# Residual copied into the projection's PSUM bank, and layer-norm statistics read from PSUM, in a four-layer cross-attention network

### Which function is being tuned?

```python
# L0: heads of 16, norm after the residual; top-2 of 8 experts
x = ln(x + attn(x, x, causal));  x = ln(x + attn(x, ctx));  x = ln(x + moe(x))
# L1: norm first, 8-bit fake quantisation in both attentions, GEGLU
x = x + attn_q(ln(x), ln(x));  x = x + attn_q(ln(x), ctx)
x = x + (a * gelu(g)) @ w2 + b2          # a, g = split(ln(x) @ w1 + b1)
# L2: heads of 64, causal
x = x + attn(ln(x), ln(ctx), causal)
# L3: heads of 16
x = x + attn(ln(x), causal);  x = x + attn(ln(x), ctx);  x = x + gelu(ln(x) @ w1 + b1) @ w2 + b2
# attn(...) ends in  o @ wo + bo
```

### What was edited?

The accumulator of every output projection moves from the ring to the first `attn_out` bank, which is now also called `X`. A step `bits` has TensorE write that bank once with a matmul that starts an accumulation; a step `seed` then copies `xb` over it (ScalarE, in one layer VectorE), and the projection accumulates on top with no start of its own. The add of the projection to `xb` is gone. `bn_stats` reads the bank; where `x` is needed later as a residual, ScalarE copies it out of the bank after the statistics, and the normalisation and the next `xb` wait for that copy. Where the residual is replaced by the norm, the normalisation reads the bank itself. In the two plain cross attentions the seed stands in front of the last two turned evictions, one beat stands ahead of each of the last five turnings, and one beat instead of three ahead of the last division. The final output is a copy from the bank instead of a sum. The norm after the experts, and the statistics of the context, are as before.

```diff
...
 
 SELF_ORDER = {
     "plain": "k0 q0 k1 s0 mx0 q1 s1 mx1 ex0 ex1 v s2 mx2 ve tp0 s3 mx3 rs0 te0 ex2 | tp1 beat4 av0 te1 ex3 | beat2 tp2 av1 fin0 te2 rs1 |"
-             " tp3 tro0 av2 te3 | av3 wh |",
+             " tp3 bits tro0 av2 te3 | seed av3 wh |",
     "wide": "q0 q1 s0 mx0 q2 s1 mx1 ex0 q3 ex1 s2 mx2 tp0 s3 mx3 rs0 te0 ex2 | tp1 av0 te1 ex3 | tp2 av1 fin0 te2 rs1 |"
-            " tp3 tro0 av2 te3 | wh0 av3 wh1 |",
+            " tp3 bits tro0 av2 te3 | seed wh0 av3 wh1 |",
     "quant": "k0 q0 v s0 mx0 s1 mx1 ve ex0 k1 q1 rc0 ex1 s2 mx2 sp0 rc1 s3 mx3 tp0 ex2 sp1 te0 | ex3 rc2 tp1 av0 sp2 te1 |"
-             " rc3 tp2 av1 sp3 te2 fin0 | tp3 av2 te3 tro0 | av3 |",
+             " rc3 tp2 av1 sp3 te2 fin0 | tp3 av2 bits te3 tro0 | seed av3 |",
 }
 
...
             if n == half:
                 out.append(("fin", L, 0))
             if n == half + 1:
-                out.append(("tro", L, 0))
+                out += [("bits", L), ("tro", L, 0)]
+            if n == (L.slots - 4 if L in (L0CA, L3CA) else half + 2):
+                out.append(("seed", L))
             if n == (L.slots - 3 if L in (L0CA, L3CA) else half + 3):
                 out.append(("wh", L))
             if fill:
...
     if L in (L0CA, L3CA, L3SA):
         last[2:2] = [("beat", L, 2)]
     if L in (L0CA, L3CA):
-        last[0:0] = [("beat", L, 3)]
+        last[0:0] = [("beat", L, 1)]
     for at, step in reversed(list(enumerate(beside))):
         last.insert(at + 1, step)
     return out + ([("wh", L)] if L.quant and not L.cross else []) + last
...
     out += [("trx", L, 0), ("trx", L, 1), ("xb", L)]
     if L in OPEN:
         out.append(("beat", L, 2))
-    out += list(after)
+    out += [("bits", L), ("seed", L)] + list(after)
     for m in range(FT + 2):
         if m < FT:
             out += [("fg", L, m), ("fa", L, m)] if L.kind == "geglu" else [("fa", L, m)]
...
 
-RING = {"trx", "ctr", "q", "k", "v", "kc", "vc", "k2", "v2", "s", "tro", "wo", "fg", "fa", "eh", "bt", "rt1", "rt2", "rt3"}
+RING = {"trx", "ctr", "q", "k", "v", "kc", "vc", "k2", "v2", "s", "tro", "fg", "fa", "eh", "bt", "rt1", "rt2", "rt3"}
 
 EMPTIED_BY = {"v": "ve", "kc": "kce", "vc": "vce", "k2": "k2e", "v2": "v2e", "s": "ex"}
+
+
+def in_bank(L):
+
+    return L is not L0SA and L is not L0LN and BEFORE[L.name] is not L0LN
+
+
+def copied(L):
+
+    return in_bank(L) and not L.replace
 
 class Plan:
...
         self.tp_act = self.order(lambda k, L: k == "te" and not L.quant)
         self.fin = self.order(lambda k, L: k == "fin")
         self.inverse = self.order(lambda k, L: k == "rs")
-        self.y = self.order(lambda k, L: k in ("ew", "fx"))
+        self.y = self.order(lambda k, L: k == "ew")
+        self.x = self.order(lambda k, L: k in ("wo", "fx"))
+        self.bits = self.order(lambda k, L: k == "bits")
+        self.seeded = {who: self.order(lambda k, L: k == "seed" and (L is L1A2) == (who == "dve")) for who in ("act", "dve")}
+        self.copied = self.order(lambda k, L: k == "ln" and copied(L))
         self.gate = self.order(lambda k, L: k == "fg")
 
...
         TP = [bank(f"turned{i}") for i in range(2)]
         O = [bank(f"attn_out{i}") for i in range(2)]
         Y = O
+        X = O[0]
 
         s = {n: sem(n) for n in [
             "ident_in", "cols_in", "half_in", "x_in", "ctx_in", "ctok_in", "rows_in", "route_in", "tables_done", "rows_done", "pad_done",
             "part_done", "clipped", "context_clipped", "context_int", "int_done", "int_act", "q_masked", "max_done", "rq_done", "rc_done", "whole_max", "scaled_dve",
             "scaled_act", "tp_done", "tp_hi", "turned", "av_done",
             "inverse_done", "fin_done", "y_full", "y_free", "hid_split", "w2_high", "w2_split", "w1_high", "w1_split", "input_high", "input_split", "b1_high", "b1_split", "gate_full", "rt_max", "rt_exp", "rt_gap", "rt_w", "comb_done", "stored"]}
...
                 B = BEFORE[L.name]
                 if B is L0LN:
                     eng.wait_ge(s["xn_done"], plan.normed["ln", B.name] + 1)
-                elif "o" in B.w:
-                    wait_emptied(eng, ("wo", B.name))
                 else:
-                    eng.wait_ge(s["y_free"], plan.y["fx", B.name] + 1)
+                    eng.wait_ge(s["x_full"], plan.x["wo" if "o" in B.w else "fx", B.name] + 1)
+
+        def wait_copied(eng, L):
+
+            if copied(L):
+                eng.wait_ge(s["x_copied"], plan.copied["ln", L.name] + 1)
+
+        def wait_seeded(eng, L):
+
+            who = "dve" if L is L1A2 else "act"
+            eng.wait_ge(s["seeded_" + who], plan.seeded[who]["seed", L.name] + 1)
 
         def wait_hT(eng, L, kind="trx"):
 
...
                 for name in ("L3_xattn_k_w", "L3_xattn_v_w"):
                     load(sp, name)
 
-                wait_full(sp, ("wo", "L0ca"))
+                sp.wait_ge(s["x_full"], plan.x["wo", "L0ca"] + 1)
                 load_expert(sp, HOME.index("attn"))
                 for e in range(SLOTS + 2, E):
                     sp.wait_ge(s["y_full"], plan.y["ew", "moe", HOME.index(HOME[e])] + 1)
...
                     sp.wait_ge(s["y_full"], plan.y["ew", "moe", last_use] + 1)
                     for name in names:
                         load(sp, name)
-                sp.wait_ge(s["y_free"], plan.y["fx", "L3ff"] + 1)
+                sp.wait_ge(s["out_ready"], 1)
                 sp.dma_start(out, x[:]).then_inc(s["stored"], 16)
                 sp.wait_ge(s["stored"], 16)
 
...
                         j = plan.slot["s", L.name, n]
                         if j >= 2:
                             wait_turned(pe, j - 2)
-                        if L is L1A2:
-
-                            for i in range(LOOP_BEATS):
+                        if L is L1A2 or L in (L0CA, L3CA) and n >= L.slots - 5:
+
+                            for i in range(LOOP_BEATS if L is L1A2 else 1):
                                 pe.matmul(TP[j % 2][0:T, 0:4 * T], ident16[0:T, 0:T], causal16[:], start=True, stop=True)
                         if L.quant:
                             wait_scaled(pe, L, n)
...
                     elif kind in ("wh", "wo"):
 
                         nk = 8 if L.wide else KT
-                        key = ("wo", L.name)
-                        half, to = int(kind == "wo"), ring_bank(key)
+                        half = int(kind == "wo")
                         if kind == "wh" and a != (1,):
-                            wait_bank(pe, key)
+                            wait_seeded(pe, L)
                             wait_weight(pe, L.w["o"])
                         wait_emptied(pe, ("tro", L.name, half))
                         tiles = range(half * nk // 2, (half + 1) * nk // 2)
                         if a:
                             tiles = tiles[a[0] * nk // 4:(a[0] + 1) * nk // 4]
                         for kt in tiles:
-                            last = pe.matmul(to[0:T, 0:D], OT[:, kt, :], wtile(L.w["o"], kt, 0, D), start=kt == 0, stop=kt == nk - 1)
+                            last = pe.matmul(X[0:T, 0:D], OT[:, kt, :], wtile(L.w["o"], kt, 0, D), start=False, stop=kt == nk - 1)
                         if half:
-                            last.then_inc(s["ring_full"], 1)
+                            last.then_inc(s["x_full"], 1)
+                    elif kind == "bits":
+
+
+                        if "o" in L.w:
+                            pe.wait_ge(s["fin_done"], plan.fin["fin", L.name, 0] + 1)
+                        else:
+                            pe.wait_ge(s["x_copied"], plan.copied["ln", L.name] + 1)
+                        pe.matmul(X[0:T, 0:D], ident16[0:T, 0:T], causal16[:, 0:D], start=True, stop=False).then_inc(s["bits_set"], 1)
                     elif kind == "f2":
                         m, = a
                         wait_emptied(pe, ("fa", L.name, m))
                         wait_weight(pe, L.w["w2"])
-                        last = pe.matmul(Y[0][0:T, 0:D], hid[:, 0, m, :], wtile(L.w["w2"], m, 0, D), start=m == 0, stop=m == FT - 1)
+                        if m == 0:
+                            wait_seeded(pe, L)
+                        last = pe.matmul(X[0:T, 0:D], hid[:, 0, m, :], wtile(L.w["w2"], m, 0, D), start=False, stop=m == FT - 1)
                         if m == FT - 1:
-                            last.then_inc(s["y_full"], 1)
+                            last.then_inc(s["x_full"], 1)
                     elif kind == "eh":
                         e, g = a
                         at = e * FT + g * GM
...
                                        ).then_inc(ring_mark(key), 1)
                     elif kind == "tables":
                         act.wait_ge(s["tables_done"], 1)
+                    elif kind == "ln" and copied(L):
+
+                        act.wait_ge(s["stats_read"], plan.norm[key] + 1)
+                        act.activation(x[:], X[0:T, 0:D], ACT.Copy).then_inc(s["x_copied"], 1)
+                    elif kind == "seed" and L is not L1A2:
+
```

(32 more changed lines are left out.)

### What did one profiled run look like?

One profiled execution on the slowest core, in us unless ns is written; L12 is line 12 of the kernel. 1 busy time (PEld: TensorE's weight loads), 2 busy tenths in 40 slices (PEclk: granted clock), 3 DMA queues, 4 the chain that ended last, 5 costly groups with the idle time before them and its releaser, 6 DMA issues.

```text
span 271.7 us, 5532 instructions; the slowest of 8 cores (267.9 to 271.7 us)
## 1 busy us (share of the span) xinstructions
PE 237.6 (87%) x1929; PEld 192.4 (71%) x1929; DVE 177.6 (65%) x447; ACT 154.0 (57%) x430; POOL 29.8 (11%) x70
## 2 busy tenths in 40 slices
PE   1997999999999999974896997999878799899885
PEld 0765778769999999762673866888766566568664
DVE  2655589856889988668758984433563754689620
ACT  2291288825677787549634995426380191379622
POOL 0002200023001000012013540100100100100010
PEclk9998899869999999996759899899999997999999
DMA  6999999999399999999000000000000000000000
GB/s 149 244 217 267 301 281 263 316 308 276 88 321 298 295 308 317 307 315 324 17 2 1 2 2 0 0 2 1 0 2 0 0 4 0 0 2 4 1 2 17
DMA packets 23035, 35.70 MB, mean 131 GB/s; under 512 B 1960, under 2 KB 19568, under 8 KB 22384
## 3 DMA queue, kind: packets, MB, share of 16 engines
q1 hardware_dynamic: 22464, 34.82, 43.9%
q10 hardware_dynamic: 544, 0.52, 0.6%
HBM read 35.23 MB, written 0.11 MB: 130 GB/s over the span
## 4 chain that ended last, share of the span: by engine, by line
PE 56%; DVE 16%; issue 12%; ACT 8%; POOL 5%; DMA 2%; SPq 0%; POOLq 0%; DVEq 0%; ACTq 0%
PE ring L655 8%; PE attn_out L843 6%; PE ring L800 5%; PE ring L832 5%; ACT P L962 4%; PE turned L741 4%; PE turned L631 4%; PE ring L714 3%; PE attn_out L777 3%; PE ring L823 3%; PE attn_out L807 3%; PE ring L722 2%; DVE negm L1286 2%; DVE P_turned L1313 2%; PE ring L669 2%
## 5 line engine op out<-in xcount | busy, mean ns | idle before, releaser
L962 ACT ACTIVATE P<-ring,negm 112x112 f32<-112x112 f32 (+1 forms) x80 | 34.7, 448 | 20.5 <-DVE negm L1286 20.0
L741 PEld LDWEIGHTS turned<-ident,P 112*125 112x125 f32 (+1 forms) x208 | 28.6, 177 | 16.3 <-DVE P_turned L1313 6.9
L741 PE MATMUL turned<-ident,P 112*125 112x112 f32 (+1 forms) x208 | 36.2, 289 | 4.1 <-DVE P_turned L1313 2.9
L1286 DVE TENSOR_REDUCE negm<-ring 112x1 f32<-112x375 f32 (+1 forms) x44 | 24.3, 560 | 8.1 <-PE ring L722 5.3
L1313 DVE TENSOR_TENSOR P_turned<-turned,P_turned 125x336 f16<-125x336 f32 (+1 forms) x44 | 23.4, 531 | 4.6 <-ACT P_turned L983 4.1
L1067 POOL TENSOR_TENSOR nrm<-mv,neghalf 112x1 f32<-112x1 f32 x11 | 6.4, 580 | 172.9 <-DVE mv L1141 172.9
L983 ACT ACTIVATE P_turned<-turned 125x336 f16<-125x336 f32 (+1 forms) x44 | 20.8, 475 | 1.4 <-PE turned L741 1.3
L962 ACT ACTIVATE P<-ring,negm,dmul 112x112 f32<-112x112 f32 (+1 forms) x32 | 17.6, 563 | 6.9 <-POOL negm L1075 6.9
L714 PE MATMUL ring<-keys_context_plain,keys_self 128*112 128x375 f16 x96 | 20.0, 328 | 0.3 <-DVE keys_self L1232 0.2
L631 PE MATMUL turned<-causal,ident 112*112 112x448 bf16 x73 | 19.8, 398 | 0.0
L962 ACT ACTIVATION_READ_ACCUMULATOR P<-ring,negm 112x1 f32 x80 | 16.8, 209 | 0.0
(11 more groups left out here) (203 smaller groups left out, 538.3 us busy)
## 6 DMA issues: line engine op xcount, KB each, us to landing
late_w<-in_L_xattn_e_w_dram SPq DMA_DIRECT2D x12, 1024.0 KB, 13.7
ff_w<-in_L_xattn_e_w_dram SPq DMA_DIRECT2D x2, 1024.0 KB, 12.5
attn_w<-in_L_xattn_e_w_dram SPq DMA_DIRECT2D x2, 1024.0 KB, 11.1
late_w<-in_L_xattn_wkv_dram SPq DMA_DIRECT2D x1, 2048.0 KB, 13.6
ff_w<-in_L_xattn_ff_w_dram SPq DMA_DIRECT2D x1, 2048.0 KB, 14.1
rows<-in_rows_dram SPq DMA_DIRECT2D x1, 1680.0 KB, 18.0
ff_w<-in_L_xattn_ff_w_dram SPq DMA_DIRECT2D x1, 1024.0 KB, 17.5
attn_w<-in_L_xattn_wq_dram SPq DMA_DIRECT2D x1, 1024.0 KB, 15.6
```

The lines of the kernel that those rows point to most:

```text
L741: last = pe.transpose(TP[j % 2][0:w, i * T:(i + 1) * T], P[0:T, j % NP, i * w:(i + 1) * w], ident[0:T, 0:T])
L962: last = act.activation(P[0:T, j % NP, cs], frm[0:T, cs], ACT.Exp, bias=negm[:, j % 4, i:i + 1], scale=scale, accum_out=sums[:, parity(L), ...
L1286: dve.tensor_reduce(negm[:, j % 4, 0:L.per], src, AX.X, ALU.max, negate=True).then_inc(s["max_done"], 1)
```

### What were the times without the change?

| | before |
|---|---|
| time, median of 3 runs | 273.61 us |
| profiled execution, its own time | 273.49 us |
| its span on the slowest core | 271.7 us |
| spans of the eight cores | 267.9 to 271.7 us |
| granted TensorE clock of the cores | 0.936 to 0.954 |
| TensorE busy | 237.6 us, 87% |
| VectorE busy | 177.6 us, 65% |
| ScalarE busy | 154.0 us, 57% |
| GpSimd busy | 29.8 us, 11% |
| instructions | 5532 |

### What happened to the run time?

The edit saved 0.74% of the run time.

| | before | after |
|---|---|---|
| time, median of 11 runs each | 273.71 us | 271.89 us |
| ratio to before | | 0.9926, 95% interval 0.9900 to 0.9952 |
| profiled execution, its own time | 273.49 us | 271.81 us |
| its span on the slowest core | 271.7 us | 270.0 us |
| median span of the cores of each die | 269.6 and 271.3 us | 266.4 and 267.4 us |

The change makes the kernel faster by 0.7%. In some executions of any kernel one die is slowed, so the ratio, the means and the medians of the experiments leave out such runs and those more than 1.5% above the fastest of their kernel, unless all runs are named.

A forecast was written before the change was run, and what follows sets the result against it. Where the boundary chain of VectorE's sum and statistics ends last, it was taken to bound the kernel. Sum: 273.6 - 1.9 (sums gone) + 0.8 (beats and seed) - 0.4 (fewer beats) - 0.4 (clock) = 271.7 us, range 269.8 to 273.3.

The forecast's parts named there:

- the statistics read the bank at no cost: At the layer boundaries: statistics read from PSUM cost the same 0.44 us, at most 0.05 us more.
- Boundaries where the sum counts: L2 and L3's three layers save 4 x 0.43 = 1.7 us, L1's cross attention half of 0.4: 1.9 us in all.
- the covering: At the router, nine beats of 2.65 us last longer than the chain beside them, so removing the sum saves nothing there.
- The end of the plain cross attentions: L0's and L3's: beats and seed delay each by 0.4 us, 0.8 us; two beats fewer return 0.2 us each.
- The clock: After L0's cross attention, added beats may hold the clock up and return 0.8 us or more; booked at half, 0.4 us.
- The rival that was to end slower: Beats and seed cost each cross attention 1.0 us, two boundaries give 0.43 us each, clock falls earlier: 275.2 us; slower 0.07.

### Why was the prediction right on the time, and where its sum was off?

The forecast was 271.7 us against 273.6, and 271.89 us was measured. Main cause: the 0.44 us sum of projection and residual has left VectorE's chain at the layer boundaries. With a sum of the same form put back at all eight, the kernel took 273.42 us, ratio 0.9991 to the kernel before (0.9948 to 1.0034), against 0.9926 (0.9900 to 0.9952) with the sums gone, and the mean core span rose from 267.12 to 269.60 us. That the statistics read the bank at no cost held: 0.44 us from either memory.

**Boundaries where the sum counts: booked four in full and one by half, of eight; it depends on the clock.** The prediction held that projections of 3.20 us cover the chain into L0's cross attention, that nine beats of 2.65 us cover the one into the router, and that the one into L1's feed-forward is covered as well; the sum was to count in full at L2 and in L3's three layers, and by half at L1's cross attention. Its step from these durations to the whole kernel failed: both were of one core at half clock. The time from the last matmul of a projection or feed-forward to the first transposes for the next layer, as I read it from the timelines of all eight cores (number of cores in brackets):

| into, us | before, at full clock | before, half clock in it | after, at full clock | after, half clock in it |
|---|---|---|---|---|
| L0 cross attention | 2.47 (4) | 3.45 to 4.01 (4) | 2.32 (2) | 3.18 to 4.01 (6) |
| router | 2.58 (7) | 2.48 (1) | 2.32 (7) | 2.83 (1) |
| L1 cross attention | | 2.40 (8) | 1.95 (3) | 2.33 (5) |
| L1 feed-forward | 2.40 (1) | 2.69 to 3.07 (7) | 1.95 (2) | 2.63 to 3.16 (6) |
| L2 and each of L3's three layers | 2.38 | 2.38 | 1.93 | 2.00 and 2.25 (2, at L3's cross attention) |

At the router, the chain of 2.58 us and not the beats (1.87 us at full clock) ended last in seven of eight cores, and 0.26 us was won: the covering was misread. Into L0's cross attention it was read rightly, even at full clock. There the projections take 1.73 us and the four beats behind them 0.76 us, and TensorE has no wait in the chain of before:

```profile
24.51 1.73 PE ring L676 x8
26.23 0.76 PE turned L631 x4
26.99 0.40 PE ring L642 x2
```

so only 0.15 us was won there. At the two L1 boundaries of the table the sum counted with 0.45 us at full clock and hardly at all at half clock. That makes about 3.1 us for a core at full clock in all these places and about 2.1 us for one at half clock in L0 and L1, where most cores were; 1.9 us were booked. The sum put back agrees, in cores with like clocks: 0.47 us in each of L1's two attentions (21.33 to 21.80 us and 30.39 to 30.86 us), 0.46 in L1's feed-forward, 0.45 in L2, 0.46 and 0.44 in L3's attentions. Over whole kernels the sum is worth 2.5 us of mean core span.

**A cost that was not booked: the seed's place in ScalarE's order.** At the entry of L1's feed-forward ScalarE waits for GpSimd's `xb`, seeds the bank, and only then evicts a value projection whose bank TensorE needs. So the layer, from its statistics to the next, took 18.40 us with no sum in it, and 18.86 us with the sum put back, against 18.38 us before: the machinery of seeding cost what the sum gave. That it is the order of the seed is read from the chain of waits; no run moved the seed. At the router, the normalisation now reads the bank, and the stretch from there through the experts grew from 54.59 to 54.72 us; the normalisation into L0's cross attention reads it too. With the sums and the old beats put back, the change's remains cost 0.45 us of mean core span.

**The end of the plain cross attentions: booked 0.8 less 0.4 us for beats and seed.** The prediction let the seed and the beats delay the turning together. The seed cost next to nothing there: ScalarE still idles 0.17 us before the eviction that follows it, and with the sums and the old beats put back L3's cross attention took 29.00 us at full clock against 28.97. The five beats cost 0.32 us (L0) and 0.33 us (L3) net of the two beats saved, 0.65 us in all at full clock. The size was near, but its share for the seed belonged to the beats.

**The clock: booked 0.4 us, more came, and from elsewhere.** The forecast hoped for full clock after L0's cross attention, at the router; but seven of eight cores had it there before, and seven have it after, so that term gave nothing. What changed most plainly, in one profiled execution of each kernel, is L3. Before, TensorE was at half clock near 223 us in 7 of 8 cores, where L3's self attention took 18.8 to 19.2 us, and at full clock in the one core where it took 18.31 us. The added matmul of 256 columns that opens the bank in each of these layers, put alone into the kernel before, removed this in all eight cores; the clock then fell in 6 of 8 cores near 252 us, in L3's cross attention, and the time stayed (ratio 1.0011). With the five beats it fell near 252 us in none of the 24 cores of three kernels; without them, but with the opening matmul, in 25 of 32. Near 223 us it still fell in 5 of the 24. So with opening matmul and beats together L3 stays at full clock in most cores. They do not give the gain by themselves: with both in place and the sum put back nothing was won.

The mean granted clock rose from 0.948 to 0.966. Over the 200 core spans of 25 runs of before, a straight line through span against clock falls by 142 us for a whole clock, which would make the rise worth 2.5 us, an estimate. By the same line the kernel with the sums put back (clock 0.964) gets 2.2 us from the clock and still ends at the mean span of before, so the additions cost about 2 us at equal clock, an estimate that the rows explain in part: 0.65 us of beats, about 0.5 us at L1's feed-forward, 0.13 us at the router, and 0.1 us of opening matmul in each plain cross attention. The rest, and the patterns of half clock in L1, which differ from core to core in one execution, stay open. So does what the beats do to the time as a whole: ten runs with the old ones had a median of 271.99 us, no different from 271.89 us.

That the total came within 0.2 us is in part luck. The sum was worth 2.5 us where 1.9 were booked, the additions cost some 2 us where 0.4 were booked, and the clock gave back 2.2 us where 0.4 were booked, the last two by the estimates above; the misses offset each other.

The rival that was to end slower (275.2 us: the cross attentions lose 1.0 us each) needed the seed to add to the beats; it was hidden, and each lost 0.32 or 0.33 us to the beats, a third of that.

### What carries over to other kernels?

Before you call a boundary covered by other work, look at the clock in which that work was timed: 3.20 us at half clock is 1.73 us at full clock, and the chain beside it does not shrink. Then look for what else stands behind that work, and at more than one core. An accumulator that already holds the residual takes an elementwise step off the chain at every boundary. Its seed stood ahead of an eviction that frees a bank and cost there what the sum had given; placing it behind is worth a try, which no run here made. Matmuls added to hold the clock are worth testing in every layer that follows, as the half-clock stretch they remove can come back one layer later.

### What did the runs show of the hardware?

VectorE reads of PSUM do not cost the same in every instruction. The normalisation of 112 x 256 elements took 0.41 us from SBUF and 0.54 us from the bank, in all cores; the line of before, then those of after, core 1 of each (ns min/median/max):

```profile
L1156 DVE TENSOR_SCALAR xn<-x,mv,nrm x9: 412/414/414, 27.0 to 258.9; 112x256 f32<-112x256 f32 x9
```

```profile
L1202 DVE TENSOR_SCALAR xn<-x,mv,nrm x7: 412/414/415, 114.9 to 254.2; 112x256 f32<-112x256 f32 x7
L1202 DVE TENSOR_SCALAR xn<-attn_out,mv,nrm x2: 544/544/544, 26.2 to 57.5; 112x256 f32<-112x256 f32 x2
```

The statistics took 0.43 us from either. The Trainium skill, Perfetto Trace Analysis, section Optimizing Scalar/DVE Operations, gives VectorE an access overhead of about 60 ns on SBUF and 125 ns on PSUM and says that the latency in a profile is about twice that. By these figures, an estimate, any read of PSUM in place of SBUF would take about 0.13 us longer. The normalisation did, the statistics did not, so the figures do not account for both, and the match of the one may be chance.

ScalarE's copy out of the bank took 0.38 us and the seed into it 0.39 us, both less than VectorE's sum. The accumulation onto a value that ScalarE wrote works once a matmul has opened the bank. The Trainium skill, PSUM — Partial Sum Buffer, section The four PSUM rules, explains why it must: only TensorE sets an element's written bit, and an element without it is overwritten. No run here left the opening matmul out of the changed kernel.

Where TensorE's clock falls can hang on one matmul of 256 columns per layer: in the kernel before it fell near 223 us in 7 of 8 cores, with the matmul added in none, but then near 252 us in 6. In the seven profiled executions of kernels that have this matmul it fell near 223 us in 6 of 56 cores.
